# Spectral convolution block: spectra kept in SBUF by channel, Legendre products in 64-column tiles, four weight buffers

**Profiler page.** How to read it: one execution, slowest core, us unless ns; L and a number is a source line. 1 busy time by engine, 2 the same in 40 slices (tenths; PEclk the granted TensorE clock), 3 DMA queues, 4 the chain that set the end, 5 groups by cost and what they waited for, 6 DMA issues and landing times.

```text
span 981.3 us, 19530 instructions
## 1 busy us (share of the span) xinstructions
PE 842.4 (86%) x7254; PEld 617.4 (63%) x7254; DVE 583.3 (59%) x1158; ACT 507.5 (52%) x1098; POOL 330.7 (34%) x198
## 2 busy tenths in 40 slices
PE   1499999999966645565799999999999999999994
PEld 1499999999964534444665665666566566556551
DVE  5887777885213233333656666666666666667553
ACT  0789889898821111111225545555554555555563
POOL 1233331233000000000014446445555554654665
PEclk9599999999987777777999999999999999999997
DMA  9533644937949699999603344254343444343332
GB/s 370 215 130 130 184 157 144 160 107 102 404 135 394 231 396 420 413 384 382 136 2 108 140 152 161 113 187 150 129 171 138 141 163 140 147 150 130 148 129 107
DMA packets 63898, 188.90 MB, mean 192 GB/s; under 512 B 21270, under 2 KB 43286, under 8 KB 53526
## 3 DMA queue, kind: packets, MB, share of 16 engines
q1 hardware_dynamic: 63862, 188.42, 54.8%
HBM read 146.20 MB, written 42.21 MB: 192 GB/s over the span
## 4 chain that ended last, share of the span: by engine, by line
issue 33%; PE 20%; POOL 16%; ACT 12%; DMA 12%; DVE 5%; SPq 2%; POOLq 0%; ACTq 0%; DVEq 0%
POOL region_x L410 15%; DMA region_s<-spec_x 9%; ACT region_u L700 7%; PE ps L481 6%; ACT region_d L708 5%; PE ps L537 4%; PE ps L443 3%; PE ps L464 2%; DVE gn_st L839 2%; PE ps L549 2%; POOL l_r L402 1%; DMA region_x<-in_w_spec 1%; SPq L295 1%; DVE region_l L963 1%; PE ps L590 1%
## 5 line engine op out<-in xcount | busy, mean ns | idle before, releaser
L402 POOL TENSOR_TENSOR l_r<-l_w,minus_half 128x8 f32<-128x8 f32 x64 | 105.4, 1647 | 478.4 <-DVE l_w L1007 478.2
L700 ACT ACTIVATE region_u<-ps,ln_r 128x128 f32<-128x128 f32 x512 | 168.2, 495 | 11.0 <-DVE ln_r L887 11.0
L410 POOL TENSOR_TENSOR region_x<-region_x,region_u 128x1024 f32<-128x1024 f32 x64 | 151.3, 2364 | 6.8 <-ACT region_x L790 6.8
L992 DVE TENSOR_TENSOR region_x<-ps,region_x 128x1024 f32<-128x1024 f32 x64 | 78.4, 1225 | 115.7 <-PE ps L657 115.7
L388 POOL TENSOR_SCALAR region_x<-region_x,gn_ab 128x1024 f32<-128x1024 f32 x64 | 75.7, 1208 | 161.8 <-DVE gn_ab L866 161.8
L464 PE MATMUL ps<-c_dft,region_u 128*128 128x128 f32 x1024 | 125.6, 279 | 1.2 <-ACT region_u L700 0.9
L776 ACT ACTIVATE region_x<-l_r 128x512 f32<-128x512 f32 x64 | 40.2, 629 | 165.0 <-POOL l_r L402 165.0
L464 PEld LDWEIGHTS ps<-c_dft,region_u 128*128 128x128 f32 x1024 | 121.1, 192 | 2.8 <-ACT region_d L708 1.7
L612 PE MATMUL ps<-region_u,skip_s 128*128 128x512 f32 x256 | 120.5, 593 | 1.4 <-DVE region_u L986 1.4
L752 ACT ACTIVATE region_l<-ps 16x1152 f32<-16x1152 f32 (+1 forms) x32 | 34.2, 1068 | 158.8 <-PE ps L537 158.6
L873 DVE BATCH_NORM_STATS2 ln_st<-ps 128x6 f32<-128x256 f32 x256 | 93.2, 411 | 30.5 <-PE ps L443 30.0
(11 more groups left out here) (65 smaller groups left out, 1176.1 us busy)
## 6 DMA issues: line engine op xcount, KB each, us to landing
region_x<-in_w_spec SPq DMA_DIRECT2D x14, 4224.0 KB, 15.6
region_x<-in_x SPq DMA_DIRECT2D x32, 1024.0 KB, 4.7
region_u<-in_x SPq DMA_DIRECT2D x32, 1024.0 KB, 5.4
out_dram<-region_x SPq DMA_DIRECT2D x64, 512.0 KB, 2.9
spec_x<-region_s SPq DMA_DIRECT2D x32, 132.0 KB, 4.5
region_u<-in_w_spec SPq DMA_DIRECT2D x1, 4224.0 KB, 14.4
region_s<-spec_x SPq DMA_DIRECT2D x16, 264.0 KB, 11.5
region_d<-spec_y SPq DMA_DIRECT2D x14, 264.0 KB
```

The costliest lines, as they stand in the source:

```text
L402: nc.gpsimd.tensor_tensor(l2_r[i % 2][:, :], l2_w[i % 2][:, :], minus_half[:, :], ALU.pow)\
L410: nc.gpsimd.tensor_tensor(ob[i % 2], r2[i % 2], xb[:, k * STEP:(k + 1) * STEP], ALU.add)\
L700: ins = nc.scalar.activation(u[h][:, :, k * BATCH + t], banks(2 * (k % REGIONS), 2)[:, t * 128:(t + 1) * 128], ACT.Copy, scale=ln_r[k % RE ...
L992: nc.vector.tensor_tensor(rr[i % 2], banks(6 if last else 2, 2), g[i % 4], ALU.add).then_inc(s_r, 1)
```

**Starting point.**

- median of 3 runs: 983.9 us
- the profiled execution: its time, its span: 983.52 us, 981.3 us
- TensorE matmul busy: 842.4 us (86%)
- TensorE weight load busy: 617.4 us (63%)
- VectorE, ScalarE, GpSimd busy: 583.3, 507.5, 330.7 us
- TensorE busy in 50 to 250 us: 49.2 to 49.5 us of each 50
- TensorE busy in 300 to 475 us: 12.7 to 16.9 us of each 25
- HBM read, written: 146.20 MB, 42.21 MB

**Task.**

```python
h = _gn(x)                                   # group norm, 32 groups
y = _ln_ch(h, ln1_g, ln1_b)                  # layer norm over the channels
xf = _sht(y)
w = w_spec_r + 1j * w_spec_i
yf = einsum('bihw,oihw->bohw', xf[:, :, :32, :32], w)
y = _isht(pad(yf)) + _conv1x1(h, skip_w, skip_b)
y = gelu(y)
z = _ln_ch(y, ln2_g, ln2_b)
z = _conv1x1(gelu(_conv1x1(z, fc1_w, fc1_b)), fc2_w, fc2_b)
out = x + gelu(y + z)
```

**Change tried.**

- Legendre products: the operands keep real and imaginary parts in separate matmuls. Each matmul has 64 stationary columns and writes partitions 0 to 63 (even channels) or 64 to 127 (odd channels). Its 33 table columns are streamed twice, 66 in all, and one copy of the result is used. A group of two chunks has 16 float32 matmuls instead of 4.
- The spectra of all samples stay in SBUF (`spec`), channels on partitions; `spec_x`'s stores and loads are gone, and a centring matrix with its rows in the order of the halves (`c_halves`) takes their place as the stationary operand of `centre`.
- Four weight buffers instead of three, each chunk's weights in four transfers. The chunk order is reversed, so that the chunk with half the weights comes first. The terms of a chunk lie in four contiguous runs (`LANES`), one for each column group of the product.
- The product stores go out from ScalarE's queue, from four buffers; the first sample's products are read back in four parts as chunks finish. The first x load for the output stage follows the last weights, as it now shares a buffer. Three inverse slices are put ahead of the last product.

```diff
+SLOT_OF = [j % 4 for j in range(CHUNKS - 1)] + [0]
 GROUPS = WAVES + POLES
+LANES = ((0, 9), (9, 17), (17, 25), (25, TERMS))
...
-    m = CHUNKS - 1 - j
-    return [(m, 0, MODES - m), (CHUNKS + j, MODES - m, CHUNKS - j)]
-
-
-def build(nc, x, w_spec, dft, legendre, inv_legendre, inv_dft, ident, group_avg, center, one_sht,
+    return [(j, 0, MODES - j), (MODES - 1 - j, MODES - j, j + 1)]
...
-        region_u = sb("region_u", WEIGHTS + PIX)
+        region_u = sb("region_u", 2 * WEIGHTS)
         region_x = sb("region_x", 2 * WEIGHTS)
         region_d = sb("region_d", COMP * C // 2)
         region_l = sb("region_l", 2 * 9 * C)
-        region_s = sb("region_s", 2 * TERMS * (2 * B + 24))
+        region_s = sb("region_s", CHUNKS * 2 * TERMS * B)
...
-              for region, at in ((region_x, 0), (region_x, WEIGHTS), (region_u, 0))]
+              for region, at in ((region_x, 0), (region_u, 0), (region_x, WEIGHTS), (region_u, WEIGHTS))]
...
+        def poles_twice(n):
+
+            return banks(6 + n % 2, 1)[:, 0:8 * TERMS].rearrange("p (a d t) -> p a d t", a=4, d=2)
+
         def poles_at(n):
 
-            return banks(6 + n % 2, 1)[:, 0:256].rearrange("p (j k) -> p j k", j=2)[:, :, 0:2 * TERMS]\
-                .rearrange("p j (a t) -> p j a t", a=2)
+            return poles_twice(n)[:, :, 0, :].unsqueeze(1)
+
+        def poles_of(s, n):
+
+            return spec[:, bass.ts(s, 1), 4 * TERMS * n:4 * TERMS * (n + 1)].rearrange("p s (a t) -> p s a t", a=4)
...
-            def store_spectra(p, half):
-                j = slice(half * CHUNKS // 2, (half + 1) * CHUNKS // 2)
-                for done in (s_la, s_dl):
-                    sp.wait_ge(done, POLES // 2 * (2 * p + 2) + POLES // 4 * (half + 1))
-                for r in range(2):
-                    for e in range(2):
-                        sp.dma_start(spec_x[j, e:C:2, r, bass.ts(p, 2), :].rearrange("j c s t -> c j (s t)"),
-                                     x_spec[64 * r:64 * r + 64, j, e, :, :].rearrange("p j s t -> p j (s t)"))\
-                            .then_inc(s_xo, 16)
...
-            def load_weights(j, s, mixed):
+                for h in range(2):
+                    load_sample(2 * p + 2 + h, h, False)
+
+
+            def load_weights(j, mixed=None):
                 if mixed is not None:
-                    sp.wait_ge(s_mix, mixed)
-                sp.dma_start(wt[s], w_spec[j, :, :, :, :]).then_inc(s_wl[s], 16)
-
-            def load_spectra(j, e, first):
-                if not first:
-                    sp.wait_ge(s_xs, j - 1)
-                sp.dma_start(xm[e], spec_x[j, :, :, :, :].rearrange("c r s t -> c r (s t)")).then_inc(s_xm[e], 16)
-
-            def store_chunk(j, e):
-                sp.wait_ge(s_ya, j + 1)
-                sp.wait_ge(s_yd, j + 1)
-                for q in range(4):
-                    nblk = (TERMS - q + 3) // 4
-                    sp.dma_start(spec_y[:, j, q:TERMS:4, :],
-                                 ys[e][32 * q:32 * q + 16, 0:nblk * C].rearrange("p (t o) -> p t o", o=C))\
-                        .then_inc(s_yo[e], 16)
+                    sp.wait_ge(s_mix, mixed + 1)
+                for t0, t1 in LANES:
+                    sp.dma_start(wt[SLOT_OF[j]][:, t0:t1, :, :], w_spec[j, :, t0:t1, :, :])\
+                        .then_inc(s_wl[SLOT_OF[j]], 16)
...
-            sp.dma_start(inv_p[0:ROWS_PAD, :, :], inv_legendre).then_inc(s_ip, 16)
-            for half in range(2):
-                store_spectra(PAIRS - 2, half)
-
             sp.wait_ge(s_tr, (B - 1) * BATCHES)
-            load_weights(0, 0, None)
+            sp.dma_start(wt[0][:, 0:MODES, 0, :], w_spec[0, :, 0:MODES, 0, :]).then_inc(s_wl[0], 16)
+            sp.dma_start(wt[0][:, MODES, :, :], w_spec[0, :, MODES, :, :]).then_inc(s_wl[0], 16)
             sp.wait_ge(s_dft, (B - 1) * WAVES)
-            load_weights(2, 2, None)
+            load_weights(1)
             sp.wait_ge(s_tr, B * BATCHES)
-            load_weights(1, 1, None)
-            for half in range(2):
-                store_spectra(PAIRS - 1, half)
-            sp.wait_ge(s_xo, 128 * PAIRS + 128)
-            for j in range(2):
-                load_spectra(j, j, True)
-
+            load_weights(2)
+            sp.wait_ge(s_dft, B * WAVES)
+            load_weights(3)
+            for j in range(4, CHUNKS - 1):
+                load_weights(j, j - 4)
+            load_weights(CHUNKS - 1, CHUNKS - 4)
             for k in range(LOADS):
                 sp.dma_start(xb[:, k * LOAD:(k + 1) * LOAD], xv[0, :, k * LOAD:(k + 1) * LOAD]).then_inc(s_xb[k], 16)
...
-                    for e, (m, _, _) in enumerate(chunk_orders(2 * n + k)):
-                        at = m * 2 * TERMS
-                        ins = nc.tensor.matmul(
-                            banks(6 + n % 2, 1)[:, k * 128:(k + 1) * 128],
-                            dft_out[:, 2 * m:2 * m + 2, :].rearrange("p r c -> p (r c)"),
-                            c_leg[:, at:at + 128], start=(e == 0), stop=(e == 1))
+                    for r in range(2):
+                        out = poles_twice(n)[:, 2 * k + r, :, :]
+                        for last, (m, _, _) in enumerate(chunk_orders(2 * n + k)):
+                            for e in range(2):
+                                table = c_leg[:, (2 * m + e) * TERMS:(2 * m + e + 1) * TERMS]
+                                ins = nc.tensor.matmul(
+                                    out[64 * e:64 * e + 64, :, :], dft_out[:, 2 * m + r, :],
+                                    table.unsqueeze(1).broadcast_to([128, 2, TERMS]), start=not last, stop=bool(last))
...
-                for blk in range((TERMS + 3) // 4):
+                for blk in range(9):
                     for r in range(2):
-                        for q in range(min(4, TERMS - 4 * blk)):
-                            t = 4 * blk + q
-                            if r == 1 and t < real:
+                        for q, (t0, t1) in enumerate(LANES):
+                            t = t0 + blk
+                            if t >= t1 or (r == 1 and t < real):
                                 continue
...
-            def centre(j, e, loaded):
-
-                pe.wait_ge(s_xm[e], 16 * loaded)
-                if not (isinstance(j, int) and j == 0):
+            def centre(j):
+
+                if j:
                     pe.wait_ge(s_xs, j)
                 for k in range(2):
-                    ins = nc.tensor.matmul(banks(6 + k, 1)[:, 0:B * TERMS], c_center[:, :], xm[e][:, k, :],
-                                           start=True, stop=True)
+                    at = (2 * j + k) * TERMS
+                    ins = nc.tensor.matmul(banks(6 + k, 1)[:, 0:B * TERMS].rearrange("p (b t) -> p b t", b=B),
+                                           c_halves[:, :], spec[:, :, at:at + TERMS], start=True, stop=True)
...
+            pe.wait_ge(s_f1, 1)
+            centre(0)
+            for j in range(CHUNKS - 1):
+                centre(j + 1)
+                product(j)
+            pe.wait_ge(s_ip, 16)
+            pe.wait_ge(s_xs, CHUNKS)
+            for i in range(3):
+                inverse_slice(0, i, True)
+            product(CHUNKS - 1)
+            inverse_slice(0, 3, True)
+            pe.wait_ge(s_ya, CHUNKS - 1)
+            pe.wait_ge(s_yd, CHUNKS - 1)
+            for i in range(4, SLICES):
...
+            def store_chunk(j):
+                act.wait_ge(s_ya, j + 1)
+                act.wait_ge(s_yd, j + 1)
+                for q, (t0, t1) in enumerate(LANES):
+                    act.dma_start(spec_y[:, j, t0:t1, :].rearrange("b t o -> b (t o)"),
+                                  ys[j % 4][32 * q:32 * q + 16, 0:(t1 - t0) * C]).then_inc(s_yo[j % 4], 16)
+
+            def load_products(k):
+                for e in range(4):
+                    act.wait_ge(s_yo[e], 64 * (k + 1))
+                for r in range(2):
+                    act.dma_start(yt[r * TERMS:(r + 1) * TERMS, 4 * k:4 * k + 4, :],
+                                  spec_y[B * r, 4 * k:4 * k + 4, :, :].rearrange("j t o -> t j o")).then_inc(s_yq[k], 16)
+
+            act.wait_ge(s_pad, 1)
+            for j in range(CHUNKS):
+                copy_product(j)
+                store_chunk(j)
+                if j == CHUNKS - 3:
+                    act.wait_ge(s_cx, CHUNKS)
+                    act.dma_start(inv_p[0:ROWS_PAD, :, :], inv_legendre).then_inc(s_ip, 16)
+                if j in (5, 9, 13):
+                    load_products((j - 5) // 4)
+            load_products(3)
```

More of the change, by code:

```diff
@@ L41, in chunk_orders, with turn_of, build @@
 def chunk_orders(j):
-    m = CHUNKS - 1 - j
-    return [(m, 0, MODES - m), (CHUNKS + j, MODES - m, CHUNKS - j)]
-def build(nc, x, w_spec, dft, legendre, inv_legendre, inv_dft, ident, group_avg, center, one_sht,
+    return [(j, 0, MODES - j), (MODES - 1 - j, MODES - j, j + 1)]
+def turn_of(j):
+    return sum(SLOT_OF[n] == SLOT_OF[j] for n in range(j + 1))
```

(151 more changed lines are left out.)

44 lines of the change are left out of this document (4 added, 40 removed).

**After the run.** Run time stayed within half a per cent, up by 0.34%.

The kernel after takes 987.3 us (median of 20 runs, 984.67 to 991.46); before takes 984.18 us (median of 20). The ratio is 1.0034, with a 95% interval of 1.0021 to 1.0047. The change makes the kernel 0.3% slower, by about 3 us; its profiled span is 986.7 us, against 981.3 us.

A forecast was written before the change was run, and what follows sets the result against it. The prediction took TensorE to bound the forward transform and DMA the mixing stage. From 984 us it took off 37 us and added 22 us for the Legendre products, giving about 968 us, range 938 to 998 us.

The forecast's parts named there:

- A Legendre group was to grow from 0.94 to 1.28 us, 22 us in all.: Forward stage, TensorE: 32 instructions at about 40 ns replace 8 a group; over 64 groups 22 us added, about 5 if overlapping wholly.
- The way to a slower kernel.: Forward stage: the two column tiles' stationary loads do not overlap, 1.85 us a group, 58 us added, near 1004 us; slower 0.26.
- The price of an instruction.: Legendre products on TensorE: about 40 ns for each of a pair of 64-column tiles with 66 columns streamed.
- Mixing was to start 7 us sooner, with no spectra through HBM.: Handover from forward stage to mixing: without the spectra's last store and first read back, mixing starts some 7 us earlier.
- The last weights were to land near 437 us.: Mixing: weights stream without a gap from about 298 us, about 57 MB in 139 us, landing near 437 instead of 473.4 us.
- A tail of 22 us was to stay between the last weights and the first output product.: Lead-in to the output stage: the 22 us from last weights to first output product stay, with a longer last product.
- The sum.: Whole kernel: 984 us less 37 saved in handover and mixing, plus 22 for Legendre products, about 968 us.

**Why the prediction was wrong.**

**The outcome.** I predicted 968 us, a clear gain; the kernel became 0.3% slower, 987.3 us. The main cause is that the narrow Legendre products lengthened the forward stage by 25 us in the profiled execution (20 to 25 us in four with this forward code): with the products of 128 columns put back and all else of the change kept, the kernel took 965.2 us, 2.0% under the kernel before. My sum held a loss of nearly that size, 22 us, for another reason. What turned its gain into a loss is the second cause: the lead-in to the output stage, from the last weights to the first output product, took 36 us where I had left it at 22 us.

**A Legendre group was to grow from 0.94 to 1.28 us, 22 us in all.** The forward stage did grow, by 25 us, but not by this mechanism; that the two numbers lie close is luck. A group grew to 1.03 us (65.9 us over 64 groups), 5.5 us in all; pairs of 64-column tiles overlap almost wholly, for which I had said about 5 us. Most of the other 19 us are gaps that the trace puts down to issue (6.5, 2.6 and 0.8 us by line, from 60 to 312 us), one of 2.3 us at the same place of the loop, and 5.4 us more of busy time in the DFT products and transposes, at the lower clock granted behind the gaps (0.91 of full speed from 172 to 210.5 us). The loop over the samples holds two samples a turn. In matmuls and weight loads alone a turn grew from about 1,030 to about 1,800 instructions (per sample 64 transposes, 128 DFT records, and 64 or 256 Legendre records, each matmul with its load). Before, no instructions were brought in from 120 to 245 us; after, there were 15 packets of 16 KB in that stretch, and samples took up to 38.6 us instead of 30.1 us. With half of the narrow matmuls left out (about 1,290 a turn) no packet was left in these turns of the loop, the gaps there vanished, and a sample took 29.7 us. That run also streamed 99 columns, so it used up instructions more slowly too; that the loop was not fetched again is shown, and how much the slower use alone would have helped is not. The longest gap, 2.6 us, stood where the loop jumps back; after the last turn, with no jump, 0.75 us were left of all gaps there. But code that runs once is not free of them either: behind the loop the Legendre runs of the last two samples stood still for 0.5 and 2.1 us.

The Trainium skill, page Runtime: NRT & Kernel Launch, section Instruction fetch mechanics, says that TensorE's instruction memory holds 2,048 instructions, refilled in blocks of 256 of 16 KB. The packets of 16 KB agree with it. There were nine in the turn from 179 to 247 us; by the page's figures that is up to 2,304 instructions, an estimate, and more than the memory holds, though the matmuls and loads alone are only about 1,800. It also says that the cost of crossing a block is mostly hidden; for six of these nine packets it was, and beside the three at the turn's end and start there were gaps of 1.6, 2.3 and 0.8 us.

**The way to a slower kernel.** My strongest case, that the stationary loads of the two tiles do not overlap and 58 us are lost, did not happen: 1.03 us a group, not 1.85. The kernel became slower through instruction supply, which I had not looked at, although the "instruction" rows of the DMA view were there to be asked, and through a longer lead-in.

**The price of an instruction.** I took 40 ns for a 64-column tile with 66 columns streamed, led by the columns. With 33 columns a run of 64 matmuls took 2.06 us instead of 2.09 us; with 99 columns the mean was 48 ns (48.7 us over 1,024). At 33 and at 66 columns this form costs 32 ns. The page TensorEngine Tiling (Array Packing) of the Trainium skill, section Instruction Overhead, says that a matmul of one column takes as long as one of 60; the step from 33 to 66 agrees with it, nearly.

**Mixing was to start 7 us sooner, with no spectra through HBM.** That part held: from the end of the Legendre work to the first centring product the handover shrank by 7 us.

**The last weights were to land near 437 us.** Shifted by the 25 us of the forward stage that is 462 us, and they landed at 465.1 us. The time was right within 3 us, the sum behind it was not. I had the stream take 139 us from the first product on; it took 149 us (316.0 to 465.1 us). That did not show because the first product came 7 us sooner than the 298 us (323 us when shifted) that I started from: the handover's gain was missing there. The inverse Legendre table, loaded early before, now shares space with the spectra and is requested at 443.5 us, when DMA is full. It takes 15.1 us and slows the stream from 423 to 268 GB/s. Without that load the kernel took 976.7 us, 10 us less, and the stream 141.6 us.

**A tail of 22 us was to stay between the last weights and the first output product.** This step failed: it is 36 us (465.1 to 501.5 us). I had mentioned a longer last product and put it at nothing. The three inverse slices (8 matmul records each) put ahead of the last product keep it back until 473.9 us, 8.7 us after its weights; the product itself has 132 matmul records instead of 68 and takes 5.8 instead of 2.4 us, 3.4 us more; and from the slice behind its read back to the first output product it takes 13.3 instead of 10.9 us. Part of this is the clock: a slice took 3.8 us at a granted clock of 0.50 (459 to 470 us) and 2.0 us in the kernel before, at 1.00; for the three slices that is 5.4 us, an estimate from these two times. The late table is not what made the tail long: without its load it was still 35.3 us. Nor is the order alone: with the product put ahead of the slices the kernel took 984.6 to 985.1 us, and the stretch from the first centring to the first output product did not shrink (190.1 and 189.5 us, against 189.2 us). The slices then stood one behind the other with VectorE's copies, behind the product. They use one pair of PSUM banks, where the kernel before takes two in turn; what a second pair, or a clock kept up, would give was not tried.

**The sum.** Predicted: minus 37 plus 22 us. Up to the first output product the traces give plus 25 (forward), minus 7 (handover) and minus 12 (mixing and lead-in, which I had at about minus 30), together plus 6 us; spans differ by 5.4 us, medians by 3.1 us. An error of about 18 us in the second half turned a gain into a small loss: 14 us are the tail, 3 us the later end of the weights. The table costs 9 to 11 us, nearly all of it in the stream of weights.

**What to carry to other kernels.**

Before splitting matmuls inside a loop, count TensorE's instructions in one turn and look for instruction packets in the DMA view of that stretch: a loop that runs without them can lose more by being fetched again (here some 19 us, with the lower clock that followed) than the split costs on the engine (5.5 us). When a buffer is given up so that something else can stay on chip, follow every load that lived there, as it may move from idle time into the middle of the busiest stream. Where a chain of small steps waits for another engine at each step, read the granted clock beside it: the steps themselves may take twice as long. And try a change of several parts one part at a time: here all the rest of the change gained 2% and the form of the Legendre products took it back.

**What the runs showed of the hardware.**

- Loops of about 1,030 and 1,290 matmuls and weight loads a turn ran on without an instruction packet in their later turns; one of about 1,800 had nine of 16 KB a turn. TensorE then stood still for 0.8 to 2.6 us at fixed places about the jump back, and went on 2 to 3 us after a packet.
- Two 64-column tiles side by side take 32 ns an instruction at 33 and at 66 streamed float32 columns, and 48 ns at 99; a single 128-column tile takes 118 ns at 128.
- Between waits for a table and for copies TensorE's granted clock fell to 0.50, and 8 matmul records of an inverse slice took 3.8 us instead of 2.0 us.
- A load of 96 partitions of 16 KB each, among loads of 8 KB pieces, brought the rate of fully busy DMA engines from 423 down to 268 GB/s for 11 us. Why was not tested.
